# A recurrent scan over slots: projected slot memory laid out by slots over four partition quarters instead of by columns

### What is the reference?

```python
def step(carry, tok):
    slots, St = carry
    ...                                        # read the slots with weights a, write the token into them with gate g
    slots = (1 - g) * slots + g * (a[..., None] * wr[:, None, :])
    xh = tok @ p_win + p_bin
    bq = xh @ b_wq + b_bq
    ba = jax.nn.softmax(bq @ b_keys.T / scale, -1)
    bindings = jnp.einsum('bn,bnd->bd', ba, slots)
    xh = xh + bindings @ bp_w + bp_b           # bp_w: 128 x 64
    ...                                        # two delta-rule layers with four heads turn xh
    slots = (1 - g2) * slots + g2 * supd       # and the result is written back into the slots
    return (slots, St), out
```

### What does the change do?

Quarter j of `base_p` now holds all 64 projected columns for the 16 slots 16j to 16j+15. At a chunk's start one product per slot (32 sequences by 64 columns) replaces four (32 by 16 columns each), written to the quarter that owns the slot. In a token, the weights `w2K` are 16 for each quarter and are made by four products of 32x16; the large product and the sum over slots have the same number of elements as before, the sum's result is 64 columns a quarter, and it goes straight to TensorE, which adds the quarters. `wide` and `part_of` are gone. A semaphore is renamed.

```diff
-        base_p = sb("base_p", [P, J * 4, N])
+        base_p = sb("base_p", [P, H, N // J])
...
                     for n in range(N):
-                        for j in range(J):
-                            mm = pe.matmul(bank[5 + n // 32][B * j:B * j + B, n % 32 * 16:n % 32 * 16 + 16], base_T[:, :, n], bp_w[:, 16 * j:16 * j + 16], start=True, stop=True)
+                        j, m = n % J, n // J
+                        mm = pe.matmul(bank[5 + m // 8][B * j:B * j + B, m % 8 * H:m % 8 * H + H], base_T[:, :, 16 * j + m], bp_w[:, :], start=True, stop=True)
                         if n % 32 == 31:
                             mm.then_inc(S["base_p_in_psum"], 1)
...
-                        pe.wait_ge(S["wide_ready"], t + 1)
-                        pe.matmul(XT_, wide[:, :, :].rearrange("p j d -> p (j d)"), same_b[:, 0:B], start=False, stop=False)
+                        pe.wait_ge(S["bound"], t + 1)
+                        pe.matmul(XT_, bind[:, :], same_b[:, 0:B], start=False, stop=False)
...
-                    act.copy(base_p[:, :, 0:32].rearrange("p d n -> p n d"), bank[5][:, :].rearrange("p (n d) -> p n d", n=32)).then_inc(S["base_p_ready"], 1)
+                    act.copy(base_p[:, :, 0:8].rearrange("p d n -> p n d"), bank[5][:, :].rearrange("p (n d) -> p n d", n=8)).then_inc(S["base_p_ready"], 1)
...
-                        step.tick(mul(w2K[:, :], omg[:, :], baK[:, :]))
+                        for j in range(J):
+                            jq, own_n = slice(B * j, B * j + B), slice(16 * j, 16 * j + 16)
+                            step.tick(mul(w2K[jq, :], omg[jq, own_n], baK[jq, own_n]))
...
-                            dve.tensor_copy(base_p[:, :, 32:64].rearrange("p d n -> p n d"), bank[6][:, :].rearrange("p (n d) -> p n d", n=32)).then_inc(S["base_p_ready"], 1)
+                            dve.tensor_copy(base_p[:, :, 8:16].rearrange("p d n -> p n d"), bank[6][:, :].rearrange("p (n d) -> p n d", n=8)).then_inc(S["base_p_ready"], 1)
                             dve.wait_ge(S["base_p_ready"], c * 2 + 3)
-                        step.tick(mul(prod_b[:, :, :], base_p[:, :, :], over_n(w2K[:, :], 16)))
+                        step.tick(mul(prod_b[:, :, :], base_p[:, :, :], w2K[:, :].unsqueeze(1).to_broadcast([P, H, N // J])))
                         step(mul(prod_c[:, 1:last, :], coefs[:, 1:last, :], over_n(w2[:, :], use)))
-                        step.tick(total(bind[:, :], prod_b[:, :, :]))
+                        total(bind[:, :], prod_b[:, :, :]).then_inc(S["bound"], 1)
                         step.tick(total(kap[:, 1:last], prod_c[:, 1:last, :]))
                         step(dve.tensor_tensor_reduce(junk[:, :], gabn[:, :], col(tau, Z.BA), -0.25, 0.0, ALU.mult, ALU.add, cwr[:, :]))
-                        mul(wide[:, :, :], bind[:, :].unsqueeze(1).to_broadcast([P, J, 16]), part_of[:, :].unsqueeze(2).to_broadcast([P, J, 16])).then_inc(S["wide_ready"], 1)
```

More of the change, by code:

```diff
@@ L605, in dispatch_six @@
         waiter, pool_waiter = sb("waiter", [1, 1]), sb("pool_waiter", [1, 1])
-        names = ("consts_ready", "chosen_ready", "count_in_psum", "wide_ready", "base_in_psum", "expert_ready", "expert_in_psum",
+        names = ("consts_ready", "chosen_ready", "count_in_psum", "bound", "base_in_psum", "expert_ready", "expert_in_psum",
                  "sel_ready", "pos_in_psum", "index_ready", "shared_sent", "chain", "pool_chain", "pool_waited")
@@ L653, in _ @@
                 pe.matmul(bank[0][0:E, E:E + 1], chosen[:, :], ones[:, 0:1], start=True, stop=True).then_inc(S["count_in_psum"], 1)
-                pe.wait_ge(S["wide_ready"], 1)
+                pe.wait_ge(S["bound"], 1)
                 pe.matmul(bank[1][:, 0:E], tiles_wide[:, :], before[0:E, 0:E], start=True, stop=True).then_inc(S["base_in_psum"], 1)
@@ L675, in _ @@
                 step(dve.tensor_reduce(tiles_col[:, :], more[0:E, 0, :], X, ALU.add))
-                dve.tensor_scalar(tiles_wide[:, :], ones[0:E, :], tiles_col[:, :], None, ALU.mult).then_inc(S["wide_ready"], 1)
+                dve.tensor_scalar(tiles_wide[:, :], ones[0:E, :], tiles_col[:, :], None, ALU.mult).then_inc(S["bound"], 1)
                 step(dve.tensor_tensor(more[:, :, :], count[:, :].unsqueeze(2).to_broadcast([P, E, B]),
@@ L1169, in scan_tokens @@
     LOADS = 11 + Z.L * (9 * J)
-    PER = 850
+    PER = 882
     QB = 3 * DH + 1
@@ L1180, in scan_tokens @@
         same_b = sb("same_b", [P, P])
-        part_of = sb("part_of", [P, J])
         bp_w = sb("bp_w", [SD, H])
@@ L1218, in scan_tokens @@
         in_rep = [sb(f"in_rep{n}", [P, Z.F]) for n in range(4)]
-        prod_b, prod_c, prod_a, prod_e, prod_y = (sb(n, [P, k, N]) for n, k in (("prod_b", 16), ("prod_c", NC), ("prod_a", NC), ("prod_e", NC), ("prod_y", CH // J)))
-        bind, wide, kap, part3, w3 = sb("bind", [P, 16]), sb("wide", [P, J, 16]), sb("kap", [P, NC]), sb("part3", [P, H]), sb("w3", [P, H])
+        prod_b = sb("prod_b", [P, H, N // J])
+        prod_c, prod_a, prod_e, prod_y = (sb(n, [P, k, N]) for n, k in (("prod_c", NC), ("prod_a", NC), ("prod_e", NC), ("prod_y", CH // J)))
+        bind, kap, part3, w3 = sb("bind", [P, H]), sb("kap", [P, NC]), sb("part3", [P, H]), sb("w3", [P, H])
         s1, logits, nmax, den, rden = sb("s1", [P, 1]), sb("logits", [P, N]), sb("nmax", [P, 1]), sb("den", [P, 1]), sb("rden", [P, 1])
         e_a, a, aK, E, omg, w2, w2K, baK, gabn, keep, cwr = (sb(n, [P, k]) for n, k in (
-            ("e_a", N), ("a", N), ("aK", N), ("E", N), ("omg", N), ("w2", N), ("w2K", N), ("baK", N), ("gabn", N), ("keep", N), ("cwr", 1)))
+            ("e_a", N), ("a", N), ("aK", N), ("E", N), ("omg", N), ("w2", N), ("w2K", N // J), ("baK", N), ("gabn", N), ("keep", N), ("cwr", 1)))
         mult = sb("mult", [P, NC])
@@ L1247, in scan_tokens @@
                  "part_ready", "early_ready", "nmax_ready", "exp_ready", "rden_ready", "E_ready", "aK_ready", "aK_in_psum", "a_T_ready",
-                 "wide_ready", "w3_ready", "xhT_in_psum", "xhT_ready", "xs_ready", "xoT_in_psum", "xoT_ready", "qkv_in_psum", "e2_in_psum", "qkv_ready", "eb_ready", "ssq_ready",
+                 "bound", "w3_ready", "xhT_in_psum", "xhT_ready", "xs_ready", "xoT_in_psum", "xoT_ready", "qkv_in_psum", "e2_in_psum", "qkv_ready", "eb_ready", "ssq_ready",
                  "nrm_ready", "no_ready", "no_seen", "oT_in_psum", "oT_ready", "r2_in_psum", "var2_ready", "rstd1_ready", "rstd2_ready", "mult_ready", "v_read",
@@ L1351, in _ @@
                                             base=B * s, pattern=[[-1, P]], channel_multiplier=1))
-                step(pool.memset(part_of[:, :], 0.0))
-                for j in range(J):
-                    step(pool.memset(part_of[B * j:B * j + B, j:j + 1], 1.0))
                 for ap in (coefs[:, :, :], row_p[:, :, :], xh_rows[:, :, :], reads[:, :, :], mult[:, :], a_T[:, :, :], base_n[:, :, :], rows[:, :, :],
```

### What did one profiled run look like?

The page is one execution under the profiler, slowest core; times in us unless marked ns, Lnnn a source line. Parts: engine busy times, 40 slices in busy tenths (PEclk is TensorE's granted clock), DMA queues, the critical chain, the costliest instruction groups (busy, mean ns, idle before and its releaser), DMA issues. The chain is left out here.

```text
span 6440.7 us, 87724 instructions
## 1 busy us (share of the span) xinstructions
PE 3127.0 (49%) x23986; PEld 2235.1 (35%) x23987; DVE 3785.7 (59%) x13166; ACT 1418.3 (22%) x5742; POOL 536.6 (8%) x620
## 2 busy tenths in 40 slices
PE   6771029980245444444444444444444448524870
PEld 4541017760123332323333223332323336413650
DVE  3346215542327979798797987979798344460111
ACT  2220003330122222222222222222222134301220
POOL 0000740007210000000000000000000000003012
PEclk8885559995565555555555555555555567657995
DMA  5002122221210010100101001010000100002431
GB/s 173 12 0 79 49 78 77 77 83 53 73 66 18 13 28 13 27 15 13 29 13 28 13 16 25 14 28 15 25 17 13 56 16 0 1 10 87 134 116 32
DMA packets 357806, 263.31 MB, mean 41 GB/s; under 512 B 92452, under 2 KB 310741, under 8 KB 355349
## 3 DMA queue, kind: packets, MB, share of 16 engines
q1 hardware_dynamic: 341031, 225.31, 12.3%
q0 software_dynamic: 16384, 33.59, 1.8%
HBM read 161.64 MB, written 97.62 MB: 40 GB/s over the span
## 5 line engine op out<-in xcount | busy, mean ns | idle before, releaser
L1394 PE MATMUL banks<-scan_prod_e,scan_same_b 128*128 128x64 f32 x1728 | 399.9, 423 | 161.6 <-DVE scan_prod_e L1592 161.6
L1394 PEld LDWEIGHTS banks<-scan_prod_e,scan_same_b 128*128 128x128 f32 x1728 | 376.0, 328 | 236.3 <-DVE scan_prod_e L1592 236.3
L1409 PE MATMUL banks<-ident,scan_no 32*16 32x32 f32 x2048 | 77.6, 230 | 493.0 <-DVE scan_no L1721 493.0
L1939 POOL MEMSET mha_head<- 128x8 f32 x1 | 0.1, 104 | 3364.3 <-POOLq L80 3364.3
L1446 PE MATMUL banks<-ident,scan_aK 32*64 32x16 f32 x512 | 50.7, 272 | 414.4 <-DVE scan_aK L1592 414.4
L1409 PEld LDWEIGHTS banks<-ident,scan_no 32*16 32x16 f32 x2048 | 42.2, 101 | 589.2 <-issue 581.6
L925 POOL DMA_INDIRECT collect_back<-results,collect_take_i x192 | 184.5, 961 | 576.7 <-DVE collect_take_i L931 518.5
L2411 DVE COPY experts_y<-banks 128x256 f32<-128x256 f32 x64 | 27.2, 424 | 327.5 <-PE banks L2369 327.5
L842 PE MATMUL banks<-w_up,experts_xT 128*128 x576 | 209.2, 445 | 0.3 <-DVE experts_xT L881 0.3
L642 POOL DMA_INDIRECT dispatched<-dispatch_stage,dispatch_put x192 | 197.3, 1028 | 57.4 <-issue 57.4
L1575 ACT COPY scan_oT<-banks 128x32 f32<-128x32 f32 x256 | 47.5, 186 | 695.4 <-PE banks L1409 695.4
(11 more groups left out here) (596 smaller groups left out, 9510.9 us busy)
## 6 DMA issues: line engine op xcount, KB each, us to landing
scan_in_rep<-record SPq DMA_DIRECT2D x524, 64.2 KB, 1.8
experts_w<-in_L_ffn_w_dram SPq DMA_DIRECT2D x128, 256.0 KB, 2.9
experts_x<-dispatched SPq DMA_DIRECT2D x288, 64.0 KB, 1.8
results<-experts_y SPq DMA_DIRECT2D x288, 64.0 KB, 1.6
dispatched<-attn_zeros SPq DMA_DIRECT2D x1, 16384.0 KB, 60.0
record<-scan_in_rec SPq DMA_DIRECT2D x8, 1028.0 KB, 3.9
dispatched<-attn_zeros SPq DMA_DIRECT2D x1, 8192.0 KB, 88.1
scan_keep_all<-keep SPq DMA_DIRECT2D x8, 1024.0 KB, 5.2
```

What stands on the lines that cost most here:

```text
L1394: mm = pe.matmul(A_, same_b[:, :], prod_e[:, i, :], start=i == 0, stop=i == last - 1)
L1409: mm = pe.matmul(OT_[32 * j:32 * j + DH, :], no[B * j:B * j + B, :], core.ident[B * j:B * j + B, B * j:B * j + B], start=True, stop=True)
```

### How fast was the old version?

| | |
|---|---|
| median of 3 runs | 6441.55 us (6441.53 to 6453.56) |
| the profiled execution | 6442.47 us, its span 6440.7 us |
| VectorE (DVE) busy | 3785.7 us, 59% of the span |
| TensorE (PE) busy | 3127.0 us, 49% |
| ScalarE (ACT) busy | 1418.3 us, 22% |
| first and last product with `base_p` (L1592, x128) | start at 1964.1 and 5009.3 us |
| mean granted TensorE clock | 0.627 of full speed |

### Did it help?

Slower: a run takes 0.64% more time than it did.

The changed kernel takes 6493.89 us (median of 5 runs) against 6445.03 us for the kernel before (5 runs): the ratio is 1.0064, 95% interval 1.0048 to 1.0081, so it is slower, by some 40 to 50 us, where 12 us less had been forecast.

A forecast was written before the change was run, and what follows sets the result against it. The prediction took VectorE to set the pace in the scan of 128 tokens. From 6441.5 us, tokens added 10 us and eight chunk starts gave back 22 us: about 6429 us, 6412 to 6450 in 8 of 10 cases.

The forecast's parts named there:

- the price of the four products: In each token, four 32x16 weight products take 0.36 us by interpolation, 0.22 us more than the one of 128x64.
- The alternative named on the slow side: Four products cost 0.56 us a token (net +36 us), nothing returns at chunk starts: 6477 us; chance of slower 0.12.
- The wide product: In each token, this VectorE operation leaves the path, saving 0.14 us.
- The large product: In each token, it, its sum and the matmul keep their element counts, so no change in time was counted.
- a projection of half the length: At a chunk's start, 64 wider TensorE products take perhaps half of the 14 us of 256 short ones.
- ScalarE's copy of the logits: At a chunk's start, the 4.04 us copy gets back perhaps 1.5 of its 3 us; if all, 6417 us.
- VectorE's first products: At a chunk's start, the 128x256 product takes 1.76 us against 0.42 us; 1.3 us a chunk come back.
- contention with the burst of short products: At a chunk's start, TensorE's burst slows copy and VectorE product; ending it earlier returns 2.8 us a chunk, 22 over eight.
- TensorE's end: At a chunk's start, not itself on the path, which goes by ScalarE's copy, two transfers through memory, then VectorE; no size.

### Why was the prediction wrong?

**The main cause.** The kernel is slower because a token's weight product was cut into four that work on the four partition quarters one after another, and VectorE doesn't overlap an operation with the one before when the quarter changes between them (start to start, such a product takes 0.195 us, and one that stays on the quarter 0.085 us). The four take 0.790 us up to the next operation where the one took 0.143 us, +0.647 us in each of 128 tokens, +83 us. Done all four on one quarter, with the same count and size, they took 0.35 us and the kernel 6438.6 us instead of 6493.9 us: of the 0.647 us, the changes of quarter are 0.44 us, and that there are four products instead of one is 0.21 us. Done as one product of 16 columns, the weights took 0.09 us and the kernel 6400.3 us, 47 us below the kernel before. The split put alone into the kernel before took it from 6447 us to 6544 and 6559 us.

**The step that failed** is the price of the four products: from the 0.14 us that a product of 64 columns takes from its start to the next, and the 0.07 us of one of a single column, the forecast interpolated 0.09 us for each product of 32x16. That interpolation is right for products on one quarter (0.085 to 0.093 us when all four stayed there) and wrong across quarters, by 0.11 us each (0.195 to 0.20 us). The forecast counted columns and overlooked that its two rows were operations on all 128 partitions, which never change quarter. The trace of before had the price already: its two consecutive 32x64 operations on the slots' coefficients (`coefs`) start 0.135 us apart in every fourth token, where both work on quarter 0, and 0.235 to 0.24 us apart in the others. The alternative named on the slow side (6477 us) had the right term, with 0.56 us for the four, and was still too cheap, since it let the four overlap as full-sized products do.

The Trainium skill, page "VectorE: DVE Perf Modes", section "Two Vector instructions with no wait between them", states as a model that an instruction whose input or output starts in another quadrant (a quarter, here) than the last one from or into that memory starts only when every earlier Vector instruction has finished. The traces agree: a product that changes quarter starts 0.195 us after the one before it, which lasts 0.166 us, and one that stays starts after 0.085 us. All the operations that stayed here stayed on the first quarter, so the runs alone don't exclude that the other quarters never overlap.

**What held in the token.** The wide product was on the path and its 0.14 us came back in full. The large product (1.225 us), its sum (1.22 us, with 64 results instead of 16) and the matmul kept their times.

**The chunk starts: right size, other route.** The forecast had 22 us back over eight starts from a projection of half the length: 12 us by ScalarE's copy of the logits out of PSUM, 10 us by VectorE's first products, both slow beside the projection's burst of short products. Measured are 22 us, but their agreement is luck. The burst shrank from some 14 us to 2.2 us in the last start, far below half. The copy came back wholly (0.59 us in place of 1.8 to 4.3 us) but counted only in the first chunk, where it starts the first transfer 3.4 us earlier. In the other seven the transfer waits for SyncE, which is still issuing the stores of the chunk before, and leaves 3.9 to 6.3 us after the copy's end; it goes 0.3 us later than before the change. These starts gained 1.9 us each on VectorE (the large product took 0.4 to 3.7 us there before and takes 0.42 us now) and 0.8 us between the issue of the first transfer and the first product. In all, the copy gave 3.4 us and VectorE 15.5 us.

**The cause given for that slowness was too simple.** The forecast took it for contention with the burst of short products. With 256 short products put back in another order the burst lasted 16.5 us, and copy and product stayed at 0.59 and 0.42 us, so neither the number of short products nor the burst's length is enough to slow them. That kernel was some 30 to 40 us slower than the changed one since TensorE's end, which the forecast called off the path, ended up on it: a start took 2.9 us longer, the first one 7.9 us. In the kernel before it was off the path by 0.5 to 1.1 us in seven of the eight starts, and VectorE was itself slowed there: in the last one the burst ended at 4672.3 us and VectorE was ready at 4672.8 us. In six of these seven the slowed large product ended within 0.3 us of the burst's end, which fits a burst that holds VectorE up in the old order of its products. No run tests that, and what slowed ScalarE and VectorE there stays open.

### What carries over to other kernels?

An operation split by partition quarters pays on VectorE for each change of quarter, about 0.11 us here for products of 16 columns and 0.10 us for operations of 64. With the price of four operations in place of one that came to 0.65 us in a chain of 22 us, from a product that does no more work than before. Before choosing a layout that needs such a split, look in the trace for neighbours that already change quarter, and compare start to start, not the durations. Where several paths meet, ask for each what else it waits for: TensorE's projection became 12 us shorter and each chunk's start after the first only 2.4 us, since the issue of transfers on SyncE was almost as late.

### What did the runs show of the hardware that had not been expected?

- VectorE, start to start, four 32x16 products in turn: 0.085 us on one quarter, 0.195 us on four quarters; four 32x64 products on four quarters 0.245 to 0.25 us. One 128x16 product takes 0.093 us and one 128x64 product 0.143 us, against 0.085 us for 32x16 and 0.135 us for 32x64 on the first quarter, so a quarter of the partitions saves next to nothing.
- TensorE, the same slots projected: from the first start to the last end, 64 products of 64 columns, quarters in turn, take 2.3 to 2.8 us; 256 of 16 columns take 14.2 to 14.9 us with quarters in turn and 16.7 us with four in turn on one quarter.
- In the kernel before, beside the burst with quarters in turn, a ScalarE copy that takes 0.59 us elsewhere took up to 4.3 us, and VectorE products out of SBUF that take 0.42 us up to 3.7 us, while GpSimd was idle. The Trainium skill, page "SBUF — State Buffer", section "SBUF: two separate sides", states that TensorE, ScalarE and VectorE's own ports never wait on anyone. These rows differ from what that would lead one to expect. No run here shows what held the engines up, nor whether it was a port.
